# A graph attention kernel: one of the four threshold comparisons of every fourth step made by GpSimd

**Trace summary.** One profiled execution on the slowest core, in us unless ns is written; L12 is line 12 of the kernel. 1 busy time (PEld: TensorE's weight loads), 2 busy tenths in 40 slices (PEclk: granted clock), 3 DMA queues, 4 the chain that ended last, 5 costly groups with the idle time before them and its releaser, 6 DMA issues. The chain is left out here.

```text
span 1635.8 us, 55666 instructions
## 1 busy us (share of the span) xinstructions
PE 1565.0 (96%) x25159; PEld 1491.3 (91%) x25159; DVE 1544.3 (94%) x2068; ACT 1498.6 (92%) x1540; POOL 104.9 (6%) x81
## 2 busy tenths in 40 slices
PE   5789999999999999999999999999999999999995
PEld 5778888999999999999999999999999999999995
DVE  6699999999989999999989999999999998999996
ACT  5499999999999999999999999999999998999992
POOL 4000000011000110010100110010100101001101
PEclk9989999999999999999999999999999999999998
DMA  6869799999999999989999889989998989998860
GB/s 185 218 157 222 185 248 223 226 227 246 235 259 241 229 227 268 260 221 211 268 256 239 214 244 271 246 204 248 238 255 233 251 209 267 249 240 216 220 153 15
DMA packets 371248, 369.01 MB, mean 226 GB/s; under 512 B 275904, under 2 KB 301376, under 8 KB 371008
## 3 DMA queue, kind: packets, MB, share of 16 engines
q1 hardware_dynamic: 369968, 364.89, 87.8%
q10 hardware_dynamic: 1040, 0.52, 0.1%
HBM read 293.80 MB, written 4.46 MB: 182 GB/s over the span
## 5 line engine op out<-in xcount | busy, mean ns | idle before, releaser
L1024 PE MATMUL psum<-weights,maskB 128*128 128x132 f16 (+1 forms) x16384 | 1498.8, 219 | 0.0
L1024 PEld LDWEIGHTS psum<-weights,maskB 128*128 128x128 fp8e4 x16384 | 1274.9, 96 | 68.5
L1020 PE MATMUL psum<-weights,edge_cols 128*128 128x264 f16 x4096 | 1118.9, 273 | 20.1 <-DVE maskB L765 20.0
L1025 PE MATMUL psum<-weights,maskB 128*128 128x33 f16 x4096 | 739.0, 180 | 0.0
L903 ACT ACTIVATE below<-hbig,steep 128x1024 fp8e4<-128x1024 f32 x672 | 706.0, 1140 | 32.9 <-DVE maskB L765 31.8
L903 ACT ACTIVATE below<-s_first,steep 128x1024 fp8e4<-128x1024 f32 x672 | 706.5, 1140 | 30.1 <-DVE maskB L765 28.6
L765 DVE TENSOR_TENSOR maskB<-below,edge_cols 128x2048 uint16<-128x2048 uint16 x512 | 623.6, 1218 | 52.7 <-issue 16.9
L1020 PEld LDWEIGHTS psum<-weights,edge_cols 128*128 128x128 fp8e4 x4096 | 399.9, 98 | 22.9 <-issue 15.5
L1025 PEld LDWEIGHTS psum<-weights,maskB 128*128 128x128 fp8e4 x4096 | 397.6, 97 | 0.0
L582 DVE TENSOR_SCALAR region<-region 128x2048 uint8<-128x2048 f32 x256 | 313.5, 1225 | 0.0
L751 DVE TENSOR_SCALAR below<-s_first,negd 128x1024 uint8<-128x1024 f32 x352 | 254.1, 745 | 3.7 <-DMA s_first<-sd_scratch 3.7
(11 more groups left out here) (95 smaller groups left out, 330.4 us busy)
## 6 DMA issues: line engine op xcount, KB each, us to landing
region<-in_adj_dram SPq DMA_DIRECT2D x256, 1024.0 KB, 8.3
s_first<-sd_scratch SPq DMA_DIRECT2D x16, 512.0 KB, 6.7
hbig<-sd_scratch SPq DMA_DIRECT2D x16, 512.0 KB, 6.5
edge_cols<-region SPq DMA_TRANSPOSE x256, 8.2
x_res<-in_x_dram SPq DMA_DIRECT2D x8, 512.0 KB, 7.4
out_dram<-x_res SPq DMA_DIRECT2D x16, 256.0 KB, 6.6
weights<-in_x_dram SPq DMA_DIRECT2D x7, 512.0 KB, 7.1
weights<-in_x_dram ACTq DMA_DIRECT2D x1, 512.0 KB, 4.2
```

Of the source, the lines that this page charges most:

```text
L1020: nc.tensor.matmul(acc_u[it][:, ::2], edge_cols[:, group % 2, j, cols], weights_all[:, k, ::2], start=False, stop=False, skip_group_check= ...
L1024: nc.tensor.matmul(acc[it][:, h::H], mB, w[:, h:4 * H - 1:H], start=False, stop=False, skip_group_check=True)
L1025: last = nc.tensor.matmul(acc[it][:, 2 * H - 1], mB, w[:, 4 * H - 1], start=False, stop=False, skip_group_check=True)
```

**Timings so far.**

- median of 3 runs: 1642.09 us (1637.92 to 1643.47)
- profiled execution, its own time: 1637.46 us
- its span in the trace: 1635.8 us
- TensorE (PE) busy: 1565.0 us, 96%
- VectorE (DVE) busy: 1544.3 us, 94%
- ScalarE (ACT) busy: 1498.6 us, 92%
- GpSimd (POOL) busy: 104.9 us, 6%
- granted TensorE clock, mean: 0.992

**Reference program.**

```python
def reference(x, adj, W, a, gamma, beta):
    h = maximum(layernorm(x), 0.0)               # x: 8192 x 128
    x = x + gat(h, adj, W, a, gamma, beta)

def gat(x, adj, W, a, gamma, beta):              # 4 heads of 32
    h = (x @ W).reshape(n, heads, head_dim)
    src = einsum('nhd,d->nh', h, a[:head_dim, 0])
    dst = einsum('nhd,d->nh', h, a[head_dim:, 0])
    e = src[:, :, None] + dst.T[None, :, :]
    e = where(e > 0, e, 0.2 * e)
    e = where(adj[:, None, :] > 0, e, -9e15)     # adj: 8192 x 8192
    attn = softmax(e, axis=-1)
    out = einsum('nhm,mhd->nhd', attn, h).reshape(n, heads * head_dim)
    return layernorm(out) * gamma + beta
```

**Modification.** In every fourth step (t mod 4 = 1) from step 5 on, GpSimd makes the comparison of head 1 into the same ring buffer, with the operation that VectorE uses. VectorE made two comparisons in three of the four odd steps of every eight, and one in the other steps; now it makes two in every fourth step (t mod 4 = 3, and step 1) and one in the others. ScalarE made three comparisons in five of every eight steps and two in the others; now it makes three in the even steps and two in the odd ones. The AND of a step with a comparison of GpSimd also waits for that. GpSimd's work for the rows now stands in its stream at steps 18 and 38 of a block.

```diff
--- before.py
+++ after.py
@@ -78,6 +78,7 @@
     PLUS, MINUS = float(0x38), float(0xB8)
     HI = 4
     FLUSH_K = 3
+    POOL_FROM = 5
     FIRST_G = 2
     GIB = 4
     GBLOCKS = NT // GIB
@@ -288,6 +289,7 @@
         edges_turned = [sem(f"edges_turned{i}") for i in range(NROW)]
         signs_made = sem("signs_made")
         below_made = sem("below_made")
+        pool_signs_made = sem("pool_signs_made")
         steep_made = sem("steep_made")
         masks_made = sem("masks_made")
         masks_used = sem("masks_used")
@@ -333,13 +335,17 @@
             eng.wait_ge(flag_made, 1)
             return eng.value_load(flag[0:1, 0:1], min_val=0, max_val=1)
 
+        def pool_signs(t):
+
+            return [1] if t % 4 == 1 and t >= POOL_FROM else []
+
         def dve_signs(t):
 
-            return [0] if t % 2 == 0 or t % 8 == 7 else [0, 1]
+            return [0, 1] if t % 4 == 3 or t % 4 == 1 and t < POOL_FROM else [0]
 
         def act_signs(t):
 
-            return [h for h in range(H) if h not in dve_signs(t)]
+            return [h for h in range(H) if h not in dve_signs(t) + pool_signs(t)]
 
         def over(ap, n):
             return ap.unsqueeze(len(ap.shape)).broadcast_to(list(ap.shape) + [n])
@@ -533,13 +539,34 @@
             takes = fast(pool)
             with pool.If(takes > 0):
 
-                for b in range(BLOCKS):
-                    for q in range(2):
-                        buf = rows_last if b == BLOCKS - 1 and q == 1 else rows_buf
-                        pool.wait_ge(rows_step[q], b * 9 + 7)
-                        nc.gpsimd.tensor_tensor(buf["var"], buf["mv"][:, :, 1], epsc[:, 0:HB], ALU.add).then_inc(var_made, 1)
-                        pool.wait_ge(var_made, b * 2 + q + 1)
-                        nc.gpsimd.tensor_tensor(buf["rstd"], buf["var"], mhalf[:, 0:HB], ALU.pow).then_inc(rows_step[q], 1)
+                def signs(t):
+
+                    b, k = divmod(t, NT)
+                    if k < 4:
+                        pool.wait_ge(rows_loaded[b % 2], 16 * H * (b // 2 + 1))
+                    if t >= DEEP:
+                        pool.wait_ge(masks_made, t - DEEP + 1)
+                    for h in pool_signs(t):
+                        nc.gpsimd.tensor_scalar(below8[:, t % DEEP, h], s_rows[b % 2][:, h], negd[:, k:k + 1, h], PLUS,
+                                                ALU.is_lt, ALU.mult).then_inc(pool_signs_made, 1)
+
+                def row_rstd(b, q):
+
+                    buf = rows_last if b == BLOCKS - 1 and q == 1 else rows_buf
+                    pool.wait_ge(rows_step[q], b * 9 + 7)
+                    nc.gpsimd.tensor_tensor(buf["var"], buf["mv"][:, :, 1], epsc[:, 0:HB], ALU.add).then_inc(var_made, 1)
+                    pool.wait_ge(var_made, b * 2 + q + 1)
+                    nc.gpsimd.tensor_tensor(buf["rstd"], buf["var"], mhalf[:, 0:HB], ALU.pow).then_inc(rows_step[q], 1)
+
+                pool.wait_ge(steep_made, 1)
+                for t in range(STEPS):
+                    b, k = divmod(t, NT)
+                    if pool_signs(t):
+                        signs(t)
+                    if b > 0 and k in (18, 38):
+                        row_rstd(b - 1, (k - 18) // 20)
+                for q in range(2):
+                    row_rstd(BLOCKS - 1, q)
             with pool.Else():
                 with pool.Fori(0, GBLOCKS) as b:
 
@@ -762,6 +789,8 @@
                         dve.wait_ge(masks_used, t - NMASK + 1)
                     dve.wait_ge(signs_made, t + 1)
                     dve.wait_ge(below_made, t + 1)
+                    if pool_signs(t):
+                        dve.wait_ge(pool_signs_made, sum(len(pool_signs(k)) for k in range(t + 1)))
                     nc.vector.tensor_tensor(maskB16[:, t % NMASK], below16[:, t % DEEP],
                                             cols16[:, group % 2, j].unsqueeze(1).broadcast_to([P, H, BI // 2]),
                                             ALU.bitwise_and).then_inc(masks_made, 1)
```

**Effect.** Run time went up by 4.2%.

The changed kernel takes 1710.82 us (median of 4 runs, 1706.67 to 1717.0) against 1642.78 us: 4.2% slower, a ratio of 1.0424 with a 95% interval of 1.0398 to 1.0451, or 68 us. The forecast was slower too, at 1674 us.

The account below looks back on a forecast made before the run. TensorE sets the loop's pace at 2.92 us a step, with VectorE hardly less full. Net +0.58 us per four steps where VectorE is full gives up to +48 us; two thirds, +32, gives 1674 us, range 1629 to 1720.

Parts of the forecast that it names:

- VectorE has no room, and what it loses there comes out at the end: Main loop's early and row-finishing stretches: VectorE is busy 99.76 and 99.81 us of 100, so lost time lengthens the kernel.
- If the two engines exclude each other, VectorE loses 0.95 us for a comparison: Every four steps of the loop: VectorE loses 0.95 us and gains 0.37, net +0.58 us in 11.66 us.
- its fills: GpSimd fills of 104 ns for 8 elements a partition and 204 ns for 128, giving the 0.95 us for 1024.
- The two rows that spoke for an exclusion: Same GpSimd addition of 4 elements: 1699 ns beside the loop, 216 ns at the end, when VectorE had nothing else.
- VectorE is spared 47 us: The change takes 63 comparisons of 0.744 us from VectorE, 47 us less work, or 0.37 us per four steps.
- the predicted case in which only GpSimd waits (1632 us): GpSimd works in VectorE's gaps; VectorE's relief removes part of TensorE's 14 us idle from 100 to 300 us; faster overall 0.30.
- Where VectorE is full the loss is up to 48 us; a third falls into waits, and 32 come out: About 200 us early and 816 us of finishing steps: up to +48 us (1690 us), two thirds taken, +32.
- the two thirds: Share of the up to +48 us taken as loss, since part should fall into waits VectorE has anyway: +32 us.
- Stretches with room lose nothing: Stretches like 600 to 700 us: four steps of VectorE take 10.98 + 0.58 = 11.56 us, against 11.66 us.

Follow-up runs that it names:

- the one with the constant: Changed kernel with VectorE comparing against constant 0.0 instead of the per-partition threshold, plus one added GpSimd comparison near the start: 1719.54 us in one run, beside 1645.04 us.

**Why the prediction was right in direction and too small.**

The forecast was slower, 1674 us where 1642 us was the time before; measured were 1710.8 against 1642.8, a loss of 68 us and not of 32. The main cause of the 68 us: GpSimd's 127 comparisons hold up VectorE, which was already nearly full. In the changed trace 153 of VectorE's 641 comparisons and 14 of its scalar_tensor_tensor instructions, which finish the rows, take about 0.79 us longer while a comparison of GpSimd runs, 133 us in all, and VectorE is busy 1633.5 us and not 1544.3. With GpSimd's comparisons left out and all else as in the change the kernel took 1635.1 us, 10 us less than the kernel before beside it (1645.0); with them made into a buffer that nobody reads or waits for, 1685.8 us. So being held up costs about 51 us. The rest, 27 us, is a wait: VectorE's AND of steps 21 and 41 of a block waits for a comparison that GpSimd begins late, behind the roots for the finished rows. With the roots moved behind that comparison the changed kernel took 1687.6 us, 42 us over the kernel before and not 68. So the 68 us are 51 and 27, less the relief of 10.

Point by point:

- *VectorE has no room, and what it loses there comes out at the end.* Right. Adding GpSimd's comparisons to the kernel before, with nobody waiting for them, made VectorE busy 123 us longer, used up 46 of its 52.7 us of idle time before the ANDs, and cost 76 us.
- *If the two engines exclude each other, VectorE loses 0.95 us for a comparison.* In part. VectorE is held up, by 1.05 us for each comparison. But the 0.95 was an estimate of how long GpSimd works, from its fills, and for that it was far off: 3.71 us with VectorE nearly idle, about 6.0 us in the loop. VectorE is shut out in pieces of about 0.79 us, one or two in nearly every comparison, and works on in between. That the price came out near was luck. The two rows that spoke for an exclusion, an addition by GpSimd of 1699 ns beside the loop and 216 ns alone, show GpSimd waiting; in that trace of the kernel before no VectorE instruction is stretched.
- *VectorE is spared 47 us.* Nearly: without GpSimd's comparisons it was busy 39 us less. As in the predicted case in which only GpSimd waits (1632 us), this is worth little in time, 10 us: the idle time before its ANDs grew from 52.7 to 89.3 us, with 29.4 of that for the adjacency's transfers and 23.9 for TensorE.
- *Where VectorE is full the loss is up to 48 us; a third falls into waits, and 32 come out.* This is the step that failed. (By its own terms, 0.58 us in each 11.66 of 1016 us, the bound is 51; the two thirds were a guess.) The sum had no term for the new wait: the AND now also needs GpSimd's comparison. At the estimated 0.95 us it would have been short beside a step of 2.9 us. At 6 us, behind roots that take another 4.3 us (0.61 and 3.69 us at 556 us of the changed kernel's trace), it is late 13 times by 1.0 to 2.2 us, and that is 24.9 us of idle VectorE. The term that the sum did have, what VectorE loses net of its relief and beyond its idle time, measured 41 us where nobody waited for GpSimd, against 32; the wait made it 68.
- *Stretches with room lose nothing.* Nearly right for what GpSimd takes. Steps 45 to 63 of a block took about 50.6 us before and 53.3 in the changed kernel, by the ends of their ANDs (means of the last seven blocks of one trace each). But they took 52.4 us in the trace without GpSimd's comparisons, and 51.4 with the comparisons beside the kernel before, so GpSimd accounts for about 1 us of the 2.7; where the rest comes from is open. Steps 4 to 45, in which rows are finished, went from 121.5 to 129.4 us, and to 125.4 with the roots behind the comparison.

The Trainium skill (SBUF — State Buffer, "SBUF: two separate sides") says that VectorE and GpSimd share a pair of memory ports under an exclusive lock, held for the whole instruction, and that the loser blocks fully; an instruction of VectorE with two inputs in SBUF takes part in it against one of GpSimd that reads SBUF. The contention is borne out. The length is not: the AND has two such inputs, and 123 of the 125 ANDs that ran wholly within a comparison of GpSimd took their usual 1.21 us. Had each comparison kept VectorE out for its whole length, at least 3.71 us, VectorE would have lost over 470 us (127 times 3.71, an estimate); the measured 133 us decide. Which VectorE instruction lets GpSimd in, and why, stays open.

**What to carry to other kernels.**

Before work goes to an idle GpSimd, ask whether VectorE is full beside it: here each 128x1024 comparison of GpSimd spared VectorE about half of one of its own, which take 0.74 us, and held it up for 1.05 us. Price the helper twice, by what it takes from the full engine and by how late its result comes, for the second by its length beside the loop (6 us here, 3.71 alone) and by what stands ahead of it in its stream. Where VectorE has room, idle time takes up such a load first: 44 to 46 us of it here.

**What the runs showed of the hardware that was not expected.**

A comparison of 128x1024 float32 to one byte takes GpSimd 3.71 us, five times VectorE's 0.74, although a fill of 128x1024 float32 by GpSimd took 1.01 us in the same run, the one with the constant. VectorE's instructions are held up in pieces of nearly one size, 0.78 to 0.87 us in the changed kernel, whether the instruction itself takes 0.34 us (scalar_tensor_tensor) or 0.74 (comparison); two ANDs with 0.38 and 0.52 us are the exceptions. With thresholds from memory the pieces fell nearly all on comparisons. With a constant, in one run, 44 fell on conversions, 38 comparisons were held up by only about 0.3 us, and 17 times GpSimd was kept out until VectorE went idle. Comparing against a constant also took VectorE 0.68 us and not 0.74.
